# A fused attention stage in a Mamba, mixture-of-experts and attention block: x streamed in by chunks, the next layer norm and router logits made inside the attention loop

## The chip, the cores and the metric

The kernel runs on one core of a Trainium2 chip. The metric is the device time of one execution in microseconds (us), lower is better. The kernel before was timed three times: 2009.97, 2009.98 and 2013.05 us, median 2009.98 us.

## What is computed

The input is `u`, 2 sequences of 2048 tokens with 256 features, float32. Four residual layers follow one another, and each gets a layer norm of its input:

```
x = x + mamba_mixer(layernorm(x))
x = x + experts(layernorm(x))        # router over 8 experts, top 2, gated FFN of width 512
x = x + attention(layernorm(x))      # has a second layer norm of its own, with weight and bias
x = x + experts(layernorm(x))        # the same weights as above
```

The attention is peculiar. It attends over the two batch entries at the same position (`scores = einsum('ibnd,jbnd->ijbn')` over a leading axis of length 2), so a token of one sequence looks at itself and at the token at the same place of the other. There are 16 heads of 64 features. For each pair of tokens this is a softmax of two scores, so the work is almost all in the projections. Its residual branch adds to the normed x, and the layer as a whole adds to x.

## The kernel before

The 4096 tokens are 32 tiles of 128 tokens; a chunk is two tiles, the same 128 positions of both sequences, so there are 16 chunks. x lies in SBUF as `X` for the whole kernel. Tokens are on the partitions. Each engine has its own instruction stream written by hand, and the streams meet at semaphores; `barrier` (line 142) joins all five. The order of work on an engine is the order of the calls in its block.

The stages in order are: load x and the mixer's weights; the mixer; norm and router of the first expert layer; 71 expert tiles (`experts`, lines 597 to 765), whose results GpSimd adds by indirect DMA to `acc_dram`; the attention; norm and router of the second expert layer; 71 expert tiles again, added to `out`. The diff touches what lies from the end of the first expert pass to the start of the second.

**Start of the attention.** After the barrier SyncE loads all of x back from `acc_dram` in two DMAs of 2 MB (`load_x`, line 267), then, on the same queue, the five weight matrices of 1 MB each (lines 839 to 843) and the two small vectors of the inner layer norm (line 846). VectorE takes `bn_stats` of all 32 tiles (line 277), makes means and reciprocal roots for all of them at once (lines 234 to 260 and 1077 to 1086, with a square root on ScalarE at line 282), and norms chunk 0 (`normed`, line 1093). TensorE transposes it (`heads`, line 1696), ScalarE scales it (line 1356), VectorE forms the difference of the two sequences (line 1099), ScalarE rounds it (line 1365) and GpSimd makes the low half (`split`, line 1508). GpSimd also makes the low halves of the weights (`split_weights`, line 1502). Matrix products are made as three products of rounded halves (`split_matmul`, lines 226 to 228).

**The attention loop.** One pass of `att` handles one chunk in two halves of 8 heads. On TensorE its order is

```
project q0,q1,kd (half 0) | att_out(c-1, 0) | project vd | heads(c+1) | transposed(c-1, 1)
project q0,q1,kd (half 1) | att_out(c-1, 1) | project vd | transposed(c, 0)
```

VectorE forms products and sums of scores (`attend`, lines 1114 to 1137), the low half of the transposed outputs (`rest`, line 1106), the inner norm of the next chunk (line 1093), and for the chunk before it the residual (`residual_a`, lines 1149 and 1154; `residual_b`, line 1162) and its `bn_stats` (line 1167). ScalarE copies out of PSUM (lines 1371, 1378, 1394), and does the exponential (line 1387). GpSimd multiplies the output of the second sequence (`second_output`, line 1515) and splits the next chunk (line 1508). Bank 0 of PSUM serves `heads` and one half of `transposed`, so `heads(c+1)` waits until `rest(c-1, 0)` has read that bank.

**Norm and router before the second expert pass.** After the loop VectorE turns the statistics into reciprocal roots, a barrier follows, and then `norm_dve`, `norm_pe`, `norm_act` and `norm_sp` pass over the 16 chunks: norm (line 318), store of the normed rows to `xn_dram` (line 369), four transposes (line 341), copy (line 332), four small matmuls with the 8 columns of the router's weight (line 350). Beside it ScalarE's queue issues the load of the experts' second weight matrix `W2`, 4 MB, (line 1226) and of expert 7's first matrix (line 1231), ScalarE rounds W2 (`round_w2`, line 548) and VectorE makes its low half (`rest_w2`, line 553), both within the pass. Then `route_dve` (lines 428 to 539) makes the top two, the gates, the positions and the lists on VectorE, ending with `IDX` (line 539). SyncE loads the bias (line 563) and stores the gates (line 566). After the next barrier GpSimd gathers the first expert tile (lines 609 and 611).

Of the kernel before, what the change touches and what calls it, by code (L numbers as in the profile page):

```python
# [33 lines left out]
MASKED = -1.0e30  # L34

# [11 lines left out]
def hybrid_block(nc: bass.Bass, u, w_in, conv_w, conv_b, dt_bias, a_log, d_skip, norm_w, w_mix_out,  # L47
# [8 lines left out]
    with ctx:  # L56
# [94 lines left out]
        loaded_x, reloaded_x = ([sem(f"{n}{b}") for b in range(2)] for n in ("loaded_x", "reloaded_x"))  # L151
# [268 lines left out]
        norm_f = [Norm(f"f{f}", G["XNB"], G["XT"], wr8, MEAN, RSTD, False, True) for f in range(2)]  # L420

        def route_dve(dve, st, f):
# [5 lines left out]
            st(dve.tensor_tensor(v3(sc), v3(BK[2][:, 0:NQ * E]), repeat(ROUTE_B[:, 0:E], NQ), ALU.add))  # L428
# [76 lines left out]
            for stored in norm_f[f].st:  # L505
                dve.wait_ge(stored, 16 * (NC // 4))
# [47 lines left out]

        def route_act(act, f):
            act.wait_ge(R[f]["exp_in"], 1)
            act.activation(G["W"], G["W"], ACT.Exp).then_inc(R[f]["exp_out"], 1)

        def route_sp(sp, f):

            for b in range(2):
                sp.wait_ge(stored_x[b], 16 * (f + 1))
# [24 lines left out]
        def experts(eng_name, eng, st, f, acc):  # L587
# [198 lines left out]
        PRD = take(2 * HF).rearrange("p (b n) -> p b n", b=2)  # L786
        XTA = ktake(3 * D)
        XTAv = XTA.rearrange("p (b k t) -> p b k t", b=3, k=KD)
        XTH, XTL = (rounded(n, "KEEP", (3 + 6 * i) * D, 6 * D).rearrange("p (s n) -> p s n", s=2)
                    for i, n in enumerate(("ATT_X_HI", "ATT_X_LO")))  # L790
        ktake(12 * D)
        KDF, VDF = ktake(HF), ktake(HF)
        WOVH, WOVL = (rounded(n, "KEEP", ktake.at[0] + i * KD * D, KD * D) for i, n in enumerate(("ATT_OV_HI", "ATT_OV_LO")))
        ktake(2 * KD * D)
        WVR = W1[:, (E - 1) * KD * 2 * HF:]
        OA = ktake(2 * HF).rearrange("p (b n) -> p b n", b=2)
# [3 lines left out]
            "w0", "w1", "w2", "w3", "w_hi", "w_lo", "xh", "tr", "xt", "xd", "xth", "split", "kd", "vd", "q0", "q1", "w4", "ov", "ov_hi", "ov_lo", "ov_used",  # L800
            "kds", "vds", "prod", "sin", "sexp", "spr", "out0", "out1", "otr", "oth", "ot", "po", "x3")}
# [7 lines left out]
        def _(sp):  # L809
# [22 lines left out]
            norm_sp(sp, norm_f[0], [lambda: None, store_sum])  # L832
# [4 lines left out]
            load_x(sp, acc_dram, reloaded_x)  # L837
            for s in range(3):
                sp.dma_start(weight(WRAW, s).rearrange("p (k n) -> p k n", k=KD),
                             w_qkv[s].rearrange("(k p) n -> p k n", p=P)).then_inc(A[f"w{s}"], 16)  # L840
            sp.dma_start(weight(WRAW, 3).rearrange("p (k n) -> p k n", k=KA),
                         w_att_out.rearrange("(k p) n -> p k n", p=P)).then_inc(A["w3"], 16)
            sp.dma_start(WVR.rearrange("p (k n) -> p k n", k=KA),
                         w_v_rows.rearrange("(k p) n -> p k n", p=P)).then_inc(A["w4"], 16)
            for s, src in enumerate((ln_w, ln_b)):
                sp.dma_start(LNWB[:, s], src.rearrange("(k p) -> p k", p=P), allow_slow_non_contiguous=True).then_inc(A["w2"], 16)
            second_route(sp)
            barrier(sp)
            norm_sp(sp, norm_f[1])
            store_x(out, 1)  # L850
# [6 lines left out]
        def _(dve):  # L857
# [206 lines left out]
            norm_dve(dve, norm_f[0], [lambda: residual(4, 6), second_half])  # L1064
            rest_w2(dve, 0)
            dve.wait_ge(norm_f[0].pj, NC)
            route_dve(dve, st, 0)
# [6 lines left out]
            stats(dve, reloaded_x)  # L1074
            rstd_steps(dve, st, 5)

            st(dve.tensor_scalar(TMP[2][:, :], VARE[:, :], -EPS, None, ALU.add))
            st.after()
            st(dve.tensor_tensor(TMP[2][:, :], TMP[2][:, :], RSTD[:, :], ALU.mult))
            st.after()  # L1080
            st(dve.tensor_tensor(TMP[2][:, :], TMP[2][:, :], RSTD[:, :], ALU.mult))
            st.after()
            st(dve.tensor_scalar(VARE[:, :], TMP[2][:, :], EPS, None, ALU.add))
            st.after()
            root(dve, st, 6, VARE, RST2)
            st(dve.tensor_tensor(RST2[:, :], RST2[:, :], RSTD[:, :], ALU.mult))
            st.clear()

            def normed(c):
                for b in range(2):  # L1090
                    q = 2 * c + b
                    need(dve, A["tr"], c)
                    dve.tensor_scalar(XH[:, b], Xv[:, ds(q, 1), :], MEAN[:, ds(q, 1)],
                                      RST2[:, ds(q, 1)], ALU.subtract, ALU.mult).then_inc(A["xh"], 1)
# [46 lines left out]
            def combine():  # L1141
# [3 lines left out]
            def residual_a(c):  # L1145

                for b in range(2):
                    q = 2 * c + b
                    st(dve.tensor_scalar(XR[:, b], Xv[:, ds(q, 1), :], MEAN[:, ds(q, 1)], RSTD[:, ds(q, 1)],
                                         ALU.subtract, ALU.mult))  # L1150
                for b in range(2):
                    q = 2 * c + b
                    st.after(st.n - 1)
                    st(dve.tensor_tensor(XR[:, b], XR[:, b], Xv[:, ds(q, 1), :], ALU.add))
                st.after()

            def residual_b(c):
                added = []
                dve.wait_ge(A["po"], 4 * c + 4)
                for b in range(2):  # L1160
                    q = 2 * c + b
                    added.append(st(dve.tensor_tensor(Xv[:, ds(q, 1), :], XR[:, b], BK[6][:, b * D:(b + 1) * D],
                                                      ALU.add)))
                for b in range(2):
                    q = 2 * c + b
                    st.after(added[b])
                    dve.bn_stats(STv[:, ds(q, 1), :], Xv[:, ds(q, 1), :]).then_inc(A["x3"], 1)
# [4 lines left out]
            def att(c, first=False, last=False):  # L1172
                if not first:
                    rest(c - 1, 0)
                if not last:
                    normed(c + 1)
                attend(c, 0, nothing if first else lambda: residual_a(c - 1))
                if not last:
                    difference(c + 1)
                if first:  # L1180
                    combine()
# [4 lines left out]
            normed(0)  # L1186
            difference(0)
            att(0, first=True)
            with dve.Fori(1, NC - 1) as c:
                att(c)  # L1190
            att(NC - 1, last=True)
            rest(NC - 1, 0)
            rest(NC - 1, 1)
            residual_a(NC - 1)
            residual_b(NC - 1)
            dve.wait_ge(A["x3"], NQ)
            rstd_steps(dve, st, 7)
# [12 lines left out]
        def _(act):  # L1210
# [13 lines left out]

            def load_w2(f):
# [3 lines left out]
            def load_w1(first):  # L1229
                for e in range(first, E):  # L1230
                    act.dma_start(W1v[:, e], w1[e].rearrange("(k p) n -> p k n", p=P)).then_inc(loaded_w1, 16)
# [612 lines left out]
```

## Time and profile before

| | us |
|---|---|
| median of three runs | 2009.98 |
| the profiled execution, as timed | 2005.89 |
| its span in the trace | 2004.1 |
| TensorE busy (share of the span) | 1727.6 (86%) |
| VectorE busy | 1271.2 (63%) |
| ScalarE busy | 732.3 (37%) |
| GpSimd busy | 677.1 (34%) |
| end of the first expert pass to the first projection of the attention | 1089 to 1129 |
| attention loop to its last matmul | 1129 to 1483 |
| norm before the second expert pass | 1487 to 1544 |
| its router | 1544 to 1585 |

The first five rows of engine times come from the page of the profile, the last four from its timeline, in us from the start of the span. Busy time of TensorE counts overlapping matmuls once; a stretch in which all five engines are little busy is one in which they wait for each other or for a DMA.

### The profile page before, as it was taken

What the parts mean: (1) busy time and instruction counts of PE and PEld (TensorE: products, weight loads), DVE (VectorE), ACT (ScalarE), POOL (GpSimd) and SP (SyncE); (2) the same over time, 40 slices, a digit from 0 to 9 for tenths busy, and PEclk for the clock granted to TensorE, in tenths of its full rate; (3) what the DMA queues carried; (4) which work ended last, traced back from release to release, by engine and by line L of the source; (5) the groups of instructions that cost most, each with busy time, mean ns of one, the idle gap of its engine ahead of it and who ended that gap; (6) DMA issues with size and microseconds to landing.
All of it is one profiled execution on the core that took longest, in us unless ns stands there. A gap on an engine that the chain in (4) does not pass through costs nothing. (4 is left out here: it accounts for less than half of the span.)

```text
span 2004.1 us, 33225 instructions
## 1 busy us (share of the span) xinstructions
PE 1727.6 (86%) x9112; PEld 1308.6 (65%) x9113; DVE 1271.2 (63%) x2505; ACT 732.3 (37%) x1454; POOL 677.1 (34%) x788
## 2 busy tenths in 40 slices
PE   3789999999835799999995499999967599999997
PEld 3777787778634566666663388888857466666664
DVE  5477767676667666666664576666654766666664
ACT  2377876776512122222221333323313022222221
POOL 2233323332300255555552412122100055555554
PEclk9999998899855799999998699999985599999999
DMA  4000000000086123332324300000027122322232
GB/s 139 1 1 0 0 0 0 0 0 0 0 314 212 22 48 48 48 46 47 48 47 106 108 1 0 0 0 0 0 100 256 35 46 47 47 47 47 48 48 38
DMA packets 79635, 100.00 MB, mean 50 GB/s; under 512 B 17488, under 2 KB 70992, under 8 KB 79088
## 3 DMA queue, kind: packets, MB, share of 16 engines
q0 software_dynamic: 27408, 38.22, 12.0%
q1 hardware_dynamic: 41232, 41.42, 6.2%
q10 hardware_dynamic: 10960, 19.92, 2.7%
q8 instruction: 18, 0.29, 0.1%
q14 instruction: 17, 0.14, 0.0%
HBM read 63.50 MB, written 36.05 MB: 50 GB/s over the span
## 5 line engine op out<-in xcount | busy, mean ns | idle before, releaser
L642 PE MATMUL BK<-W,KEEP 128*128 x1136 | 546.7, 604 | 2.4 <-ACT KEEP L668 2.4
L642 PEld LDWEIGHTS BK<-W,KEEP 128*128 128x128 f32 x1136 | 196.2, 192 | 152.5 <-issue 145.1
L677 ACT ACTIVATE HIDDEN_HI<-BK 128x512 fp32r<-128x512 f32 x142 | 84.8, 597 | 468.3 <-PE BK L652 468.3
L933 DVE SCALAR_TENSOR_TENSOR PHASE<-PHASE 128x256 f32<-128x256 f32 x288 | 133.9, 531 | 102.2 <-ACT PHASE L1247 102.2
L609 POOL COPY IDC<-IDX 128x1 int32 (+1 forms) x142 | 103.7, 730 | 259.5 <-SPq L145 239.8
L226 PE MATMUL BK<-W_HI,HIDDEN_HI 128*128 x568 | 171.9, 303 | 3.3 <-DVE HIDDEN_LO L742 3.3
L228 PE MATMUL BK<-W_HI,HIDDEN_LO 128*128 x568 | 159.7, 281 | 0.0
L227 PE MATMUL BK<-W_LO,HIDDEN_HI 128*128 x568 | 159.4, 281 | 0.0
L611 POOL DMA_INDIRECT KEEP<-xn_dram,IDC x142 | 143.3, 1009 | 41.9 <-POOL IDC L609 41.9
L684 DVE COPY GATE<-KEEP 128x1 f32 x142 | 21.8, 154 | 192.4 <-PE BK L642 192.4
L693 DVE TENSOR_TENSOR KEEP<-BK,X 128x512 f32<-128x512 f32 x142 | 98.3, 692 | 70.8 <-PE BK L642 70.8
L1476 POOL TENSOR_TENSOR PHASE<-PHASE 128x512 f32<-128x512 f32 x32 | 41.4, 1295 | 256.5 <-ACT PHASE L1293 256.5
L622 POOL DMA_INDIRECT out<-KEEP,IDC x71 | 114.0, 1606 | 37.2 <-POOL IDC L620 37.2
L1515 POOL TENSOR_TENSOR KEEP<-KEEP,PHASE 128x512 f32<-128x512 f32 x32 | 39.5, 1234 | 257.3 <-PE BK L1722 149.3
L668 ACT ACTIVATE KEEP<-BK 128x256 f32<-128x256 f32 x142 | 54.6, 385 | 195.4 <-PE BK L630 195.4
L622 POOL DMA_INDIRECT acc_dram<-KEEP,IDC x71 | 113.2, 1594 | 35.5 <-POOL IDC L620 35.5
L652 PEld LDWEIGHTS BK<-CST,KEEP 128*128 128x128 f32 x568 | 71.0, 141 | 74.4 <-issue 74.4
L620 POOL COPY IDC<-IDX 128x1 int32 (+1 forms) x142 | 25.8, 181 | 266.1 <-DVE KEEP L706 261.3
L698 DVE SCALAR_TENSOR_TENSOR KEEP<-KEEP,GATE 128x512 f32<-128x512 f32 x142 | 106.7, 752 | 12.8
L226 PEld LDWEIGHTS BK<-W_HI,HIDDEN_HI 128*128 128x128 f32 x568 | 107.3, 189 | 5.5 <-issue 5.5
L689 DVE TENSOR_TENSOR HIDDEN_LO<-BK,HIDDEN_HI 128x512 fp32r<-128x512 f32 x140 | 96.8, 692 | 21.4 <-ACT HIDDEN_HI L677 12.9
L226 PE MATMUL BK<-ATT_W_HI,ATT_X_HI 128*128 128x512 f32 x256 | 105.4, 412 | 5.4 <-POOL ATT_X_LO L1508 5.4
(267 smaller groups left out, 4377.8 us busy)
## 6 DMA issues: line engine op xcount, KB each, us to landing
W<-in_w ACTq DMA_DIRECT2D x9, 1024.0 KB, 17.2
PHASE<-in_w ACTq DMA_DIRECT2D x2, 4096.0 KB, 16.9
xn_dram<-KEEP SPq DMA_DIRECT2D x32, 256.0 KB, 5.7
X<-in_b SPq DMA_DIRECT2D x2, 4096.0 KB, 12.8
X<-in_u SPq DMA_DIRECT2D x2, 2048.0 KB, 12.4
acc_dram<-X SPq DMA_DIRECT2D x2, 2048.0 KB, 10.4
X<-acc_dram SPq DMA_DIRECT2D x2, 2048.0 KB, 11.1
out<-X SPq DMA_DIRECT2D x2, 2048.0 KB, 10.4
```

The costliest lines, as they stand in the source:

```text
L226: pe.matmul(out, hi, w_hi, start=start, stop=False)
L227: pe.matmul(out, hi, w_lo, start=False, stop=False)
L228: return pe.matmul(out, lo, w_hi, start=False, stop=stop)
L609: st(eng.tensor_copy(IDC[:, p:p + 1], IDX[:, ds(t, 1)]))
L611: eng.indirect_dma_start(out=XG[:, p, :], out_offset=None, in_=xn_dram, in_offset=bass.IndirectOffsetOnAxis(ap=IDC[:, p:p + 1], axis=0)).t ...
L622: eng.indirect_dma_start(out=acc, out_offset=bass.IndirectOffsetOnAxis(ap=IDC[:, 2 + p:3 + p], axis=0), in_=YO[:, p, :], in_offset=None, c ...
L642: i = eng.matmul(BK[2 * p + n][:, :], XTF[:, p, k, :], W1v[:, ds(e, 1), k, n * HF:(n + 1) * HF], start=k == 0, stop=k == KD - 1)
L677: eng.activation(HTH[:, p], BK[5][:, :], ACT.Copy).then_inc(r["hth"], 1)
L689: eng.tensor_tensor(HTL[:, 1 - p], BK[5][:, :], HTH[:, 1 - p].bitcast(f32), ALU.subtract).then_inc(r["ht"], 1)
L693: eng.tensor_tensor(HB[:, p], BK[2 * p + 1][:, :], B1[:, ds(e, 1), HF:2 * HF], ALU.add).then_inc(r["hb"], 1)
L698: eng.scalar_tensor_tensor(HB[:, p], HB[:, p], GATE[:, p:p + 1], HA[:, p], ALU.mult, ALU.mult).then_inc(r["gated"], 1)
L933: ins = dve.scalar_tensor_tensor(ACC[:, m], XB[:, m, :, s:s + P], CW[:, m, s:s + 1], ACC[:, m], ALU.mult, ALU.add)
```

## The change

Four things are done, all between the two expert passes.

- **x is streamed.** SyncE loads x in 16 chunk DMAs of 256 KB, four of them ahead, and announces each on `x_here`. The five weight matrices of the attention move from SyncE's queue to ScalarE's. The two small vectors stay on SyncE, behind the first four chunks and the clearing of the router's semaphores. When a chunk is finished SyncE stores its x to `out` and its normed rows to `xn_dram` (`store_chunk`).
- **Statistics three chunks ahead, on VectorE alone.** `spreads` takes `bn_stats` and `bn_aggr` of chunk c+3 (before attention) and of chunk c-1 (after attention); `scales` makes the reciprocal roots of both by an integer shift and three Newton steps, without ScalarE's square root. For chunks 0 to 2 this happens ahead of the loop.
- **The loop ends with norm and logits of the finished chunk.** ScalarE takes over the inner norm (`normed`), the residual (`residual`) and the norm of chunk c-2 (`next_normed`), and copies its transposes and logits. TensorE gets `next_transposed(c-2)` and `logits(c-2)` (4 transposes, 4 small matmuls) in the second half of each pass from c = 2 on, and both for the last two chunks after the loop. `heads(c+1)` moves up to right behind `project q0,q1,kd`, ahead of `att_out(c-1, 0)`. The separate pass of the norm is gone.
- **Loads on SP.** W2, expert 7's first matrix and the biases B2 are now loaded by SyncE after the barrier that ends the attention. `round_w2` follows the router's exponential on ScalarE, and `rest_w2` follows `route_dve` on VectorE.

The diff, cut to its core:

```diff
 def route_dve(dve, st, f, logits, rows_stored):
-    st(dve.tensor_tensor(v3(sc), v3(BK[2][:, 0:NQ * E]), ...))
+    st(dve.tensor_tensor(v3(sc), v3(logits), ...))
...
 # SyncE
-load_x(sp, acc_dram, reloaded_x)
-for s in range(3): sp.dma_start(weight(WRAW, s)..., w_qkv[s]...)       # and w_att_out, w_v_rows
+for c in range(4):
+    load_chunk(c)
+second_route(sp)
+for s, src in enumerate((ln_w, ln_b)):
+    sp.dma_start(LNWB[:, s], ...).then_inc(A["lnwb"], 16)
+for c in range(NC):
+    sp.wait_ge(x_loaded[c % 4], 16 * (c // 4 + 1))
+    sp.sem_inc(A["x_here"], 1)
+    if c + 4 < NC:
+        load_chunk(c + 4)
+    if c >= 5:
+        store_chunk(c - 5)
+for c in range(NC - 5, NC):
+    store_chunk(c)
 barrier(sp)
-norm_sp(sp, norm_f[1])
-store_x(out, 1)
+load_w2(sp, 1)
+load_w1(sp, E - 1)
 route_sp(sp, 1)
...
 # VectorE
-stats(dve, reloaded_x)
-rstd_steps(dve, st, 5)
+def spreads(c):
+    before, after = c + 3 < NC, c >= 1
+    if before:
+        dve.wait_ge(A["x_here"], c + 4)
+    for n, (there, q) in enumerate(((before, 2*c + 6), (before, 2*c + 7), (after, 2*c - 2), (after, 2*c - 1))):
+        if there:
+            st(dve.bn_stats(LNS[:, n], Xv[:, ds(q, 1), :]))
+    st.after()
+    for n, there in enumerate((before, before, after, after)):
+        if there:
+            st(dve.bn_aggr(LNV[:, n], LNS[:, n]))
+    st.after()
+    ...
+def scales(c):
+    dve.wait_ge(A["spread"], c + 4)
+    st(dve.tensor_single_scalar(bits, LNW.bitcast(i32), 1, ALU.arith_shift_right))
+    st.after()
+    st(dve.tensor_scalar(bits, bits, -1.0, RSQRT_BITS, ALU.mult, ALU.add))
+    for n in range(3):
+        st.after()
+        st(dve.tensor_tensor(LNT, LNP, LNP, ALU.mult))
+        st.after()
+        st(dve.scalar_tensor_tensor(LNT, LNT, -0.5, LNW, ALU.mult, ALU.mult))
+        st.after()
+        st(dve.scalar_tensor_tensor(r if n == 2 else LNP, LNT, 1.5, LNP, ALU.add, ALU.mult))
+    ...                                  # RSTD, and two products for the biases LNN
 def att(c, first=False, last=False):
     if not first:
         rest(c - 1, 0)
-    if not last:
-        normed(c + 1)
-    attend(c, 0, nothing if first else lambda: residual_a(c - 1))
+        scales(c - 1)
+    attend(c, 0, nothing)
     ...
-    attend(c, 1, nothing if first else lambda: residual_b(c - 1))
+    attend(c, 1, nothing if first else lambda: residual(c - 1))
+    spreads(c)
...
+rest(NC - 1, 0); scales(NC - 1); rest(NC - 1, 1); residual(NC - 1); spreads(NC); scales(NC)
 barrier(dve)
-norm_dve(dve, norm_f[1])
-rest_w2(dve, 1)
-dve.wait_ge(norm_f[1].pj, NC)
-route_dve(dve, st, 1)
+dve.wait_ge(A["logits_out"], NC)
+route_dve(dve, st, 1, LOGITS, ...)
+rest_w2(dve, 1)
...
 # ScalarE: order of one pass
+transposed(c-1,0), kd_copy(c,0), heads(c+1), normed(c+2), residual(c-1), exps(c,0), vd_copy(c,0),
+transposed(c-1,1), round_heads(c+1), next_normed(c-2), kd_copy(c,1), next_transposed(c-2),
+exps(c,1), vd_copy(c,1), logits(c-2)
...
 # TensorE
 def att(c, par, first=False, last=False, second=False):
     project(c, par, 0, slice(0, 3))
+    if not last:
+        heads(c + 1)
     if not first:
         att_out(c - 1, 1 - par, 0)
     project(c, par, 0, slice(3, 4))
-    if not last:
-        heads(c + 1)
     ...
     project(c, par, 1, slice(0, 3))
+    if third:
+        next_transposed(c - 2)
     if not first:
         att_out(c - 1, 1 - par, 1)
     project(c, par, 1, slice(3, 4))
+    if third:
+        logits(c - 2)
     transposed(c, 0)
...
+next_transposed(NC - 2); logits(NC - 2); next_transposed(NC - 1); logits(NC - 1)
 barrier(pe)
-norm_pe(pe, norm_f[1], BK[2])
 route_pe(pe, 1)
```

## Rows read from the trace of the kernel before

**Rows 1.** The page: its first line.
```profile
span 2004.1 us, 33225 instructions
```

**Rows 2.** Windows by stage: PE, PEld, DVE, ACT, POOL busy (count), clock, DMA share, GB/s.
```profile
1151.00:1458.00 307.00, 295.55 (x1743) 256.25 (x1741) 212.06 (x532) 94.60 (x187) 62.94 (x44) 1.00 0.00 0
...
1488.00:1544.00 56.00, 40.24 (x192) 39.37 (x192) 20.05 (x36) 17.71 (x21) 0.00 (x0) 0.50 0.76 261
```

**Rows 3.** Timeline at the attention's start: start, duration, engine, line, [idle before].
```profile
1089.10 2.43 SPq L267 DMA_DIRECT2D X<-acc_dram  x2
...
1097.83 5.33 DVE L277 BATCH_NORM_STATS2 STATS<-X  x16 [17.69 <-DMA X<-acc_dram]
...
1108.11 8.96 POOL L1502 TENSOR_TENSOR ATT_W_LO<-PHASE,ATT_W_HI 128x2048 fp32r<-128x2048 f32 x2 [25.40 <-ACT ATT_W_HI L1344]
...
1112.61 4.53 DVE L235 TENSOR_TENSOR TMP<-STATS 128x32 f32<-128x32 f32 x1
...
1119.03 0.19 DVE L256 TENSOR_TENSOR TMP<-TMP,VARE 128x32 f32<-128x32 f32 x1
1119.25 0.18 DVE L258 TENSOR_SCALAR TMP<-TMP 128x32 f32<-128x32 f32 x1
...
1129.03 0.80 PE L226 MATMUL BK<-ATT_W_HI,ATT_X_HI 128*128 128x512 f32 x1 [4.39 <-POOL ATT_X_LO L1508]
```

**Rows 4.** DMA issues by line: count, KB each, median us to landing.
```profile
PHASE<-in_ln_w SPq DMA_DIRECT2D x1, 1.0 KB, 9.4
```

**Rows 5.** Waits within 1151 to 1458: total us, times, longest.
```profile
DVE PHASE L1114 <- ACT KEEP L1371: 57.4, 29, 2.5
...
DVE ATT_O_LO L1106 <- ACT ATT_O_HI L1394: 19.6, 14, 1.4
...
DVE KEEP L1137 <- PE BK L1722: 10.7, 14, 0.8
PE BK L1722 <- ACT KEEP L1356: 8.9, 12, 0.8
```

**Rows 6.** Timeline of one pass of the loop.
```profile
1298.03 1.29 DVE L1114 TENSOR_TENSOR PHASE<-BK,KEEP 128x512 f32<-128x512 f32 x2 [2.51 <-ACT KEEP L1371]
...
1301.54 0.60 ACT L1378 ACTIVATE KEEP<-BK 128x512 f32<-128x512 f32 x1 [0.28 <-PE BK L228]
...
1301.57 0.75 DVE L1167 BATCH_NORM_STATS2 STATS<-X  x2
...
1303.05 1.54 POOL L1515 TENSOR_TENSOR KEEP<-KEEP,PHASE 128x512 f32<-128x512 f32 x1 [7.04 <-DVE PHASE L1133]
...
1303.76 1.29 DVE L1106 TENSOR_TENSOR ATT_O_LO<-BK,ATT_O_HI 128x512 fp32r<-128x512 f32 x2
...
1306.40 0.40 PE L226 MATMUL BK<-ATT_OV_HI,ATT_X_HI 128*128 128x512 f32 x1
...
1312.72 1.02 ACT L1356 ACTIVATE KEEP<-BK,PHASE 128x256 f32<-128x256 f32 x2
...
1322.92 0.60 ACT L1378 ACTIVATE KEEP<-BK 128x512 f32<-128x512 f32 x1 [0.27 <-PE BK L228]
```

**Rows 7.** Timeline from the loop's end through norm and router.
```profile
1482.83 0.75 DVE L1162 TENSOR_TENSOR X<-PHASE,BK 128x256 f32<-128x256 f32 x2 [1.36 <-PE BK L228]
...
1487.46 2.67 DVE L318 TENSOR_SCALAR KEEP<-X,MEAN,RSTD 128x256 f32<-128x256 f32 x8 [0.32 <-POOLq L145]
...
1508.28 0.91 PEld L341 LDWEIGHTS BK<-CST,KEEP 128*128 128x128 f32 x4
...
1511.83 1.72 PE L350 MATMUL BK<-WR,KEEP 128*128 128x8 f32 x8
...
1529.29 8.90 DVE L553 TENSOR_TENSOR W_LO<-PHASE,W_HI 128x2048 fp32r<-128x2048 f32 x4 [1.52 <-ACT W_HI L548]
...
1543.80 0.42 DVE L428 TENSOR_TENSOR KEEP<-BK,ROUTE_B 128x256 f32<-128x256 f32 x1 [5.61 <-PE BK L350]
...
1584.84 0.18 POOL L609 COPY IDC<-IDX 128x1 int32<-128x1 int32 x1 [111.38 <-SPq L145]
```

More of the change, by code:

```diff
@@ L1084, in _ @@
[L1084 to L1094, printed above, removed]
+            def spreads(c):
+                before, after = not isinstance(c, int) or c + 3 < NC, not isinstance(c, int) or c >= 1
+                if before:
+                    dve.wait_ge(A["x_here"], c + 4)
+                for n, (there, q) in enumerate(((before, 2 * c + 6), (before, 2 * c + 7), (after, 2 * c - 2),
+                                                (after, 2 * c - 1))):
+                    if there:
[5 more added lines that the diff above has]
+                st.after()
+                if before:
+                    st(dve.tensor_scalar(LNW[:, 4:6], LNV[:, 0:2, 1], 1.0 + EPS, EPS * EPS, ALU.mult, ALU.add))
+                dve.tensor_scalar(LNW[:, 0:4], LNV[:, :, 1], EPS, None, ALU.add).then_inc(A["spread"], 1)
@@ L1394, in transposed, with att @@
                     act.activation(OTH[:, b], BK[7 - 7 * b][:, :], ACT.Copy).then_inc(A["oth"], 1)
-            def att(c, s, first=False, last=False):
+            def att(c, s, first=False, last=False, second=False):
+                third = not first and not second
                 if not first:
@@ L1399, in att @@
                 kd_copy(c, 0)
+                if not last:
+                    heads(c + 1)
+                if not (isinstance(c, int) and c + 2 >= NC):
+                    normed(c + 2)
+                if not first:
+                    residual(c - 1)
                 exps(c, 0)
                 vd_copy(c, 0)
-                if not last:
-                    heads(c + 1)
-                if not last:
-                    round_heads(c + 1, 1 - s)
                 if first:
@@ L1756, in att_out, with next_transposed, logits, att @@
                     i.then_inc(A["po"], 1)
-            def att(c, par, first=False, last=False):
+            def next_transposed(c):
+                pe.wait_ge(A["xn"], c + 1)
+                need(pe, A["logits_out"], c)
+                for j in range(2 * KD):
+                    i = pe.transpose(BK[5][:, j * P:(j + 1) * P], XN[:, j // KD, (j % KD) * P:(j % KD + 1) * P], ident)
+                i.then_inc(A["xn_tr"], 1)
+            def logits(c):
+                pe.wait_ge(A["xn_t"], c + 1)
+                for b in range(2):
+                    for k in range(KD):
+                        i = pe.matmul(BK[5][:, b * E:(b + 1) * E], XNT[:, b * KD + k, :], wr8[:, k, :],
+                                      start=k == 0, stop=k == KD - 1)
+                i.then_inc(A["logits"], 1)
+            def att(c, par, first=False, last=False, second=False):
+                third = not first and not second
                 project(c, par, 0, slice(0, 3))
+                if not last:
+                    heads(c + 1)
                 if not first:
@@ L1762, in att @@
                 project(c, par, 0, slice(3, 4))
-                if not last:
-                    heads(c + 1)
                 if first:
@@ L1769, in att @@
                 project(c, par, 1, slice(0, 3))
+                if third:
+                    next_transposed(c - 2)
                 if not first:
@@ L1772, in att @@
                 project(c, par, 1, slice(3, 4))
+                if third:
+                    logits(c - 2)
                 transposed(c, 0)
```

243 lines of the change are left out of this document (158 added, 85 removed).

## The prediction

> **What bounds the kernel now.** I read the stages first, in the windows and the timeline, because a share over the whole span mixes a stage that TensorE fills with one in which everybody waits. Three stretches lie between the expert passes.
>
> The start runs from SyncE's first load at 1089.10 to the first projection at 1129.03 [rows 3]: 40 us in which TensorE has next to nothing. VectorE sits idle 17.69 us until x has landed at 1097.83, needs all tiles' statistics before it norms the first one, and is then held by `L235`, a sum of 32 columns that took 4.53 us beside GpSimd's weight splits (8.96 us for two, from 1108.11).
>
> The loop is TensorE's. It is busy 295.55 of 307 us at a granted clock of 1.00, which is 2.4 GHz [rows 2], and its largest wait there is 8.9 us, for the ScalarE copy of `heads` ahead of `transposed` [rows 5]. Two equal copies of neighbouring chunks stand at 1301.54 and 1322.92 [rows 6]: 21.38 us per chunk. VectorE is busy 212.06 us of the 307, so 14.8 us per chunk (the window holds 307 / 21.38 = 14.36 chunks).
>
> Norm and router follow. The last residual starts at 1482.83, the norm pass at 1487.46, the router at 1543.80, and GpSimd's first gather step stands at 1584.84 [rows 7]. In the norm pass the clock is 0.50, 1.2 GHz [rows 2].
>
> **The change, part by part,** against the profiled execution's span of 2004.1 us [rows 1].
>
> (a) *Start.* Only chunk 0 must land before statistics begin. 2 MB had landed 8.7 us after the issue [rows 3]; 256 KB should need half of it. But SyncE announces it after four loads, the clearing of semaphores and the two vector loads, say at 1096. Each of three chunks then costs VectorE four statistic instructions, about 1.3 us, and a root of some 14 small dependent steps at the 0.22 us between `L256` and `L258` [rows 3], 3.1 us: with waits 5 us each, so 15 us, to 1111. ScalarE waits for the two vectors, whose landing took 9.4 us [rows 4]: issued at about 1095, there at 1104. It then rounds a weight, norms, rounds the next one, and GpSimd splits both (4.5 us each) before it splits chunk 0: to about 1116. VectorE's third root falls beside these splits and is held by them as `L235` was. After it come difference, rounding and split, some 3.5 us. I take the first projection at 1120, **-9 us**. Bounds: -13 if VectorE isn't held, -2 if weights or vectors land late, since the five weight loads and the chunk loads start together now. One rule speaks against this part. The Trainium skill (DMA: Bandwidth & Descriptors, section "Issuing engines are not separate DMA queues") says that DMAs of all issuers run on the same 16 engines and that another issuer saves only the time to issue. By it the move to ScalarE's queue alone would give nothing, and the gain must come from the order and the size of the x loads; no row here separates the two.
>
> (b) *Loop, TensorE.* The wait for `heads` goes: 8.9 us over 14.36 chunks plus small change, 0.6 to 0.7 us per chunk. Added are four transposes and four matmuls of 8 columns. In the norm pass at 1.2 GHz the four transposes take 0.91 us of weight loads and the eight records of `L350` (one chunk's worth; each of its four matmuls shows as two) 1.72 us [rows 7]; at 2.4 GHz half of it, 0.45 and 0.86. That is +1.3 us for each of 14 chunks.
>
> (c) *Loop, VectorE and ScalarE.* VectorE loses the inner norm, the residual's two steps and the old statistics, four pairs at 0.75 us [rows 6], 3.0 us. It gains four `bn_stats` (1.4), four `bn_aggr`, which no row shows (0.1 us each if they overlap like independent small ones, 0.4 if they cost a `bn_stats`; I take 0.2, since they read six numbers), two sums and the root (3.1): 5.7 us, net +2.7. ScalarE gains six activations at about 0.5 us (two in 1.02 [rows 6]) and two copies, 3.9 us per chunk; it is busy 6.6 of 21.4 us and has room. What decides is where these lie. `spreads` stands ahead of `rest(c-1, 0)`, and `heads(c+1)`, now earlier, shares bank 0 with it. Today `rest` ends 1303.76 + 1.29 = 1305.1, 7.0 us behind `L1114` at 1298.03; with +2.9 us of `spreads` and -0.7 us of old statistics it ends at 1307.2 or so. TensorE would reach `heads` where it starts the `OV` products today, 1306.40 [rows 6], plus the 1.3 us of (b), 1307.7. That leaves half a microsecond; I charge 0.2 us per chunk for the passes that miss. `scales` delays the first half's `attend` by 3 us, but its results are wanted by `transposed(c, 0)` at the end of the pass, and the rounding of the next chunk as late: hidden. The stores of finished chunks and the x loads run beside a loop whose DMA share is 0.00 [rows 2]: hidden.
>
> (b) and (c) together: 14 x (-0.7 + 1.3 + 0.2) = **+11 us**. Bounds 0 (small matmuls cheaper, nothing missed) and +26 (1 us missed per chunk beyond it).
>
> (d) *Tail.* Today the last residual at 1482.83 leads to the barrier's end at 1487.46, 4.7 us after TensorE. Now residual, two `bn_stats`, aggregate and root, 5 us; two activations 1.0; transposes 1.1; copy 0.7; logits 1.8; copy 0.4; barrier 0.3: 10.4 us. **+6 us** (bounds +3 and +9).
>
> (e) *Norm pass.* From 1487.46 to 1543.80 [rows 7]: **-56.3 us**. Its norm, transposes and logits are paid in (b), (c) and (d).
>
> (f) *W2's low half* stood within that pass. Now it follows `IDX` on VectorE, ahead of the barrier: 8.90 us [rows 7] in the open, **+8.9 us**. Router itself: 1543.80 to 1584.84, unchanged 41 us. Under it SyncE's queue must move 4 + 1 + 1 + 4 MB and the gates; at the 261 GB/s of the norm window [rows 2] that is 40 us of the 50 available: hidden, with up to +10 if the gates land last.
>
> Sum: -9 + 11 + 6 - 56.3 + 8.9 = -39.4. Span 1964.7, and with the 1.8 us that the profiled execution has outside its span, 1966.5. That execution was 4 us faster than the median of 2009.98; the same step from the median gives 1970.6. I say **1968**.
>
> **Rivals.**
>
> *The early transposes wait.* If `bn_aggr` costs 0.4 us or `rest` comes later, each pass loses 1 us more: +14, 1982. For it: the slack of half a microsecond. Against: ScalarE's part of that chain is short.
>
> *The second input's port.* `L235` shows that a VectorE sum of two SBUF tensors can stand still while GpSimd works, and GpSimd works about 4.4 us per chunk (two times 1.25 and 1.85). The roots add eleven such steps per chunk. Were they held for most of that, `rest` and `attend` come 2 us later in each pass: +28, 1996. Against it: `scales` runs some 3 us after GpSimd's 1303.05 + 1.54 ended [rows 6]. The Trainium skill (SBUF — State Buffer, on the port pair shared by VectorE and GpSimd) calls it an exclusive lock for two-input operations, held for the whole instruction; the 4.53 us of `L235` agree.
>
> *The loop becomes a ring, slower than before.* VectorE's work of 14.8 + 2.7 us and its waits of today, (57.4 + 19.6 + 10.7) / 14.36 = 6.1 us [rows 5], make 23.6 us per chunk; with ScalarE's norm and residual ahead of the exponential, 2 us in the same chain, 25.6. If the waits stay whole, a chunk takes 25.6 for 21.38: +59 instead of +11, 2016. It beats the rest from 21.38 + 50.4 / 14 = 25.0 us per chunk. Against it: those waits are waits for TensorE, which shrink when VectorE is late.
>
> *The queue comes last.* W2 or the gates land after `rest_w2`: +10, 1978.
>
> *A better start and no misses:* 1956.
>
> **Chances.** Forecast 0.60, early transposes 0.14, port 0.06, ring 0.08, queue 0.06, better 0.06. The forecast's bounds of (a), (b) and (d) reach about 12 us to either side; to leave out no more than the ring, the port and a little more, the range is 1953 to 1988. Faster by over 0.2% (4 us, about what a measurement of this kernel can tell from no change) has 0.90, slower 0.08, within it 0.02.
>
> **What would show it.** In the changed profile: first projection near 1120; 22.2 us between equal instructions of neighbouring chunks; no wait of TensorE above 0.5 us in a pass; `L553`'s counterpart in the open for 8.9 us behind `IDX`; the router's first sum some 10 us after the last large matmul. The prediction is wrong if the chunk takes over 24 us, if VectorE's small steps read microseconds beside GpSimd, or if the barrier ahead of the experts waits for SyncE.

## The result and the profile after

The changed kernel takes 1960.41 us (median of four executions, 1955.33 to 1965.26) against 2010.53 us for the kernel before on the same chip: a ratio of 0.9748, 95% interval 0.9713 to 0.9783. On another chip it was run again beside the last three experiments: 1963.66 us (1955.48 to 1966.58) against 2003.35 us, ratio 0.9784 (0.9752 to 0.9817). The forecast was 1968 us, range 1953 to 1988.

The page of the profile after, its head and sections 1 and 2 [answers to rows 1]:

```profile
span 1963.5 us, 33484 instructions
...
PE 1714.9 (87%) x9112; PEld 1295.0 (66%) x9113; DVE 1275.2 (65%) x2718; ACT 780.6 (40%) x1560; POOL 675.1 (34%) x788
...
PEclk9999889988865599999999699999996699999999
```

**A yardstick.** All kernels of this study have the same code up to the first expert pass, yet in their profiled executions SyncE's first action in the attention stands at anything from 1081.35 to 1097.02 us; the kernel before has it at 1089.10 [rows 3], this one at 1095.48. The difference lies in stages that nobody changed, and it is as large as the spread of the timed executions (1955 to 1966). The expert pass behind takes the same: 2004.1 - 1584.84 = 419.3 us before, 1963.5 - 1544.09 = 419.4 us after. So terms are read from here on as **stage**: from SyncE's first load of the attention to the first gather step of the second expert pass. Before it is 1584.84 - 1089.10 = 495.74 us [rows 3, 7], after 1544.09 - 1095.48 = 448.61 us, **-47.1 us**; in the second profile of the changed kernel it is 448.37. The sum had said -39.4.

Windows of the kernel after: the start, the loop's window of [rows 2], twelve passes of the loop, and norm's tail with the router (columns as there); the second block is the kernel before in the same twelve passes:

```profile
1095.00:1125.00 30.00, 1.32 (x5) 0.95 (x6) 11.28 (x63) 11.02 (x11) 11.23 (x4) 0.50 0.78 263
1151.00:1458.00 307.00, 305.75 (x1871) 266.97 (x1870) 236.95 (x748) 144.66 (x290) 61.42 (x42) 1.00 0.09 29
1170.00:1440.00 270.00, 269.96 (x1657) 235.83 (x1656) 209.60 (x665) 128.46 (x258) 53.37 (x37) 1.00 0.09 29
1494.00:1545.00 51.00, 17.41 (x68) 15.42 (x68) 47.14 (x86) 7.83 (x6) 0.63 (x2) 0.50 0.59 209
```

```profile
1170.00:1440.00 270.00, 261.13 (x1548) 226.93 (x1548) 187.34 (x476) 81.83 (x162) 53.69 (x37) 1.00 0.00 0
```

TensorE is now busy 305.75 of 307 us in the loop where it was 295.55, and 269.96 of 270 in the twelve passes, where it was 261.13; the DMA share there rose from 0.00 to 0.09.

Timeline of the start, kernel after (the rows of `L1126` and `L1155` are the first and last of one root of three):

```profile
1095.48 2.17 SPq L864 DMA_DIRECT2D X<-acc_dram  x4
1099.69 0.37 SPq L878 DMA_DIRECT2D PHASE<-in_ln_w  x1
1100.73 0.75 DVE L1126 BATCH_NORM_STATS2 PHASE<-X 128x6 f32<-128x256 f32 x2 [5.13 <-SPq L881]
...
1104.29 0.17 DVE L1155 TENSOR_SCALAR RSTD<-KEEP 128x2 f32<-128x2 f32 x1
...
1111.71 1.91 ACT L1404 ACTIVATE ATT_W_HI<-PHASE 128x2048 fp32r<-128x2048 f32 x1 [28.44 <-DMA PHASE<-in_ln_b]
...
1113.77 9.18 POOL L1611 TENSOR_TENSOR ATT_W_LO<-PHASE,ATT_W_HI 128x2048 fp32r<-128x2048 f32 x2 [24.68 <-ACT ATT_W_HI L1404]
...
1117.34 1.23 DVE L1164 TENSOR_TENSOR KEEP<-KEEP 128x256 f32<-128x256 f32 x1 [5.20 <-ACT KEEP L1453]
...
1124.76 0.80 PE L227 MATMUL BK<-ATT_W_HI,ATT_X_HI 128*128 128x512 f32 x1 [8.93 <-POOL ATT_X_LO L1617]
```

Chunk 0 is announced 5.2 us behind the first load, VectorE has finished all three roots at 1112.1, and ScalarE stands still until the two small vectors have landed at 1111.71. From there the path is ScalarE's rounding, GpSimd's two splits (9.18 us) and its split of the chunk. VectorE isn't on it: its difference ends at 1118.57 and ScalarE's rounding of the chunk at 1119.44, 3.5 us before GpSimd is free.

One pass of the loop, kernel after, and the waits of twelve passes (1170 to 1440):

```profile
1300.47 1.40 DVE L1126 BATCH_NORM_STATS2 PHASE<-X 128x6 f32 x4
1301.91 0.38 DVE L1130 BATCH_NORM_AGGREGATE PHASE<-PHASE 128x2 f32<-128x6 f32 x4
...
1303.02 1.29 DVE L1171 TENSOR_TENSOR ATT_O_LO<-BK,ATT_O_HI 128x512 fp32r<-128x512 f32 x2 [0.46 <-DVE PHASE L1133]
1304.36 0.66 PE L1805 MATMUL BK<-CST,PHASE 128*128 128x128 f32 x4
...
1312.06 1.27 DVE L1164 TENSOR_TENSOR KEEP<-KEEP 128x256 f32<-128x256 f32 x1
```

```profile
ACT KEEP L1468 <- PE BK L229: 53.6, 25, 3.6
...
DVE PHASE L1179 <- ACT KEEP L1468: 23.3, 12, 2.1
...
ACT PHASE L1411 <- DVE KEEP L1158: 14.9, 12, 1.3
...
PEld BK L1805 <- DVE ATT_O_LO L1171: 3.9, 11, 0.5
```

`L1171` is `rest`, `L1805` the transposes of `heads(c+1)`: they wait for `rest` in every pass, for 3.9 / 11 = 0.35 us. The wait is that of the weight load (PEld); no wait of TensorE's matmuls stands in the list. The wait for ScalarE's copy of `heads` [rows 5] has gone. Equal instructions of neighbouring chunks stand 21.85 us apart (`L1805` at 1304.36 and 1326.17 gives 21.81); the same measure gives 21.36 before. This distance is called the period below.

The loop's end, kernel after [answers to rows 7]:

```profile
1484.52 0.75 DVE L1211 TENSOR_TENSOR X<-PHASE,BK 128x256 f32<-128x256 f32 x2 [2.61 <-PE BK L229]
...
1489.07 1.09 ACT L1427 ACTIVATE KEEP<-X,KEEP 128x256 f32<-128x256 f32 x2 [2.18 <-DVE KEEP L1158]
...
1492.01 1.87 PE L1878 MATMUL BK<-WR,KEEP 128*128 128x8 f32 x8 [0.69 <-ACT KEEP L1434]
...
1494.21 0.42 DVE L429 TENSOR_TENSOR KEEP<-PHASE,ROUTE_B 128x256 f32<-128x256 f32 x1 [5.18 <-POOLq L146]
...
1503.52 19.38 SPq L578 DMA_DIRECT2D xn_dram<-KEEP  x2
...
1535.10 8.90 DVE L553 TENSOR_TENSOR W_LO<-PHASE,W_HI 128x2048 fp32r<-128x2048 f32 x4
...
1544.09 0.18 POOL L621 COPY IDC<-IDX 128x1 int32<-128x1 int32 x1 [68.62 <-SPq L146]
```

SyncE's last issue, the gates, blocks its queue for 19.38 us, but ends at 1522.9, 12 us before the router does. `rest_w2` stands in the open between router and gather.

| term | from ... to | before | after | measured | forecast |
|---|---|---|---|---|---|
| (a) | first load to first projection | 39.93 | 29.28 | -10.65 | -9 |
| (b), (c) | to the last residual, called loop below | 353.80 | 359.76 | +5.96 | +11 |
| (d) | to the norm pass before, to the router after | 4.63 | 9.69 | +5.06 | +6 |
| (e) | norm pass | 56.34 | none | -56.34 | -56.3 |
| router | to the start of `IDX` | 40.71 | 40.78 | +0.07 | 0 |
| (f) | `IDX` to the first gather step | 0.33 | 9.10 | +8.77 | +8.9 |
| sum | | 495.74 | 448.61 | -47.13 | -39.4 |

### The profile page after: what moved, and what is told of

It reads as the page before. It is cut to its first block and busy times, and to the rows that moved or that the text cites. A ratio compares the mean times of both kernels' runs of the same rounds, so it can differ in the third digit from the quotient of the medians.

```text
span 1963.5 us, 33484 instructions
## 1 busy us (share of the span) xinstructions
PE 1714.9 (87%) x9112; PEld 1295.0 (66%) x9113; DVE 1275.2 (65%) x2718; ACT 780.6 (40%) x1560; POOL 675.1 (34%) x788
## 5 line engine op out<-in xcount | busy, mean ns | idle before, releaser
L701 DVE TENSOR_TENSOR HIDDEN_LO<-BK,HIDDEN_HI 128x512 fp32r<-128x512 f32 x140 | 96.8, 692 | 21.5 <-ACT HIDDEN_HI L689 12.9
## 6 DMA issues: line engine op xcount, KB each, us to landing
X<-in_u SPq DMA_DIRECT2D x2, 2048.0 KB, 12.5
acc_dram<-X SPq DMA_DIRECT2D x2, 2048.0 KB, 10.4
```

The costliest lines, as they stand in the source:

```text
L701: eng.tensor_tensor(HTL[:, 1 - p], BK[5][:, :], HTH[:, 1 - p].bitcast(f32), ALU.subtract).then_inc(r["ht"], 1)
```

## The experiments

Each changes the kernel after in one place. Where a single execution stands behind a number it is read from the stage, its parts or the chunk period, which agree within 0.3 us between the two profiles of the unchanged kernel after; the total can't carry it. These are `logits_twice` (1980.48 us in all), `heads_back` (1978.86), `stats_extra` (1970.86), `rest_first` (1961.43), `rest_first_extra` (1967.99), `vectors_first` (1971.20) and `vectors_and_split` (1955.00).

**W2's low half behind the barrier** (`w2_behind_gather`). VectorE makes it after the last barrier, and the experts wait for it on a semaphore of its own.

```diff
-            rest_w2(dve, 1)
             barrier(dve)
             dve.wait_ge(loaded_b, 64)
+            rest_w2(dve, 1)
```

> VectorE makes the low half of W2 for the second expert pass behind the barrier instead of ahead of it; TensorE waits for it ahead of its first down projection. Theory (the 8.9 us stand in the open): in the changed kernel GpSimd's first gather step follows IDX by 8.9 us; here it follows at once, VectorE's 8.9 us fall under the gather and the first tile's up projections, in which it sat idle 9.03 us in the kernel before, and the time falls by 8 to 9 us. Rival (the queue comes last): the gates' store on SyncE's queue lands late, and the barrier waits for it instead; the first gather comes 0 to 4 us sooner. Second rival (shared port): VectorE's two-input subtractions of 2.3 us each hold GpSimd's first copies and descriptor writes, and half of the gain is lost.

Measured: 1955.97 us (1949.58 to 1957.36), ratio to the kernel before 0.9739 (0.9694 to 0.9784), which its total can't tell from the change's 0.9748 (0.9713 to 0.9783); the stage can. The gather starts 0.33 us behind `IDX` instead of 9.10, and the stage is 439.63 us, 9.0 less. Not all of it is kept. GpSimd's first two gathers now run beside VectorE's subtraction and take 2.5 times as long:

```profile
1535.09 2.55 POOL L626 DMA_INDIRECT KEEP<-xn_dram,IDC  x1 [0.59 <-POOL IDC L624]
...
1539.23 2.76 POOL L626 DMA_INDIRECT KEEP<-xn_dram,IDC  x1 [0.28 <-POOL IDC L624]
...
1545.72 0.97 POOL L626 DMA_INDIRECT KEEP<-xn_dram,IDC  x1 [0.50 <-POOL IDC L624]
```

In the kernel after they take 1.05 and 1.00 us. The first transposes of the gathered rows come 5.2 us behind the gather step instead of 3.34, so 7.1 us of the 9.0 remain; that part of the stated rival came true. Term (f) is a cost of placement, as forecast.

**The added TensorE work twice** (`logits_twice`): each pass makes the four transposes and four small matmuls of the finished chunk two times over, into the same places.

```diff
-                for j in range(2 * KD):
+                for j in [*range(2 * KD)] * 2:
...
-                for b in range(2):
+                for b in [0, 1] * 2:
```

> Each chunk's four transposes and four router matmuls are issued twice, with the same result. Theory (the loop is TensorE's, and what it is given comes out one to one): the period of a chunk grows from 21.84 us by the price of a set, 0.43 us of transposes and 0.86 to 0.95 us of matmuls, so to 23.1 to 23.2 us. Rival (the sets lie in waits that TensorE has anyway, such as the wait ahead of the early transposes): the period grows by 0.5 us or less.

Measured: period 23.17 us, +1.32 per chunk; loop 379.60 us, +19.8. The transposes go from 0.60 us for four to 1.03 for eight, the matmuls from 0.95 to 1.85: 1.33 us more. This work lies whole on TensorE's path, at the price that (b) gave it.

**`heads` in its old place** (`heads_back`): on TensorE and ScalarE `heads(c+1)` goes back behind the second projection and the exponential.

```diff
                 project(c, par, 0, slice(0, 3))
-                if not last:
-                    heads(c + 1)
                 if not first:
                     att_out(c - 1, 1 - par, 0)
                 project(c, par, 0, slice(3, 4))
+                if not last:
+                    heads(c + 1)
```

> The transposes of the next chunk go back behind the second-half projection of the values, on TensorE and on ScalarE, as in the kernel before. Theory (moving them up removed the wait for ScalarE's copy, 0.7 us per chunk, and put 0.35 us of wait for VectorE's rest in its place): the period goes from 21.84 to about 22.2 us, and TensorE shows waits ahead of the transposes of the outputs again. Rival (the early place gives nothing, its own wait eats it): 21.84 us or less. If ScalarE, with its new norm behind the copy, is late, 22.5 us or more.

Measured: period 22.83 us, +0.98, stage +13.2. TensorE waits for ScalarE again, now longer than in the kernel before (8.9 over 12 waits [rows 5]):

```profile
PEld BK L1831 <- ACT KEEP L1453: 13.9, 12, 1.3
...
PE BK L1831 <- ACT KEEP L1453: 11.1, 12, 1.1
```

TensorE's matmuls wait 11.1 / 12 = 0.93 us here and waited 8.9 / 12 = 0.74 in the kernel before. Of what was expected, the 22.2 us didn't come, and the case "ScalarE is late, 22.5 us or more" did. A likely reason is that ScalarE now makes more activations in a pass, with the residual's two ahead of the copy; the run doesn't separate this. The early `heads` is worth 0.98 us per chunk in this kernel, more than the 0.74 us of wait that it removed in the old one.

**Four more `bn_stats` per pass** (`stats_extra`): each `bn_stats` of the loop is made twice, the second into scratch, about 1.4 us of VectorE ahead of `rest`.

```diff
                         st(dve.bn_stats(LNS[:, n], Xv[:, ds(q, 1), :]))
+                        st(dve.bn_stats(STv[:, n], Xv[:, ds(q, 1), :]))
```

> Every pass takes its bn_stats twice, the second four into an unused tile: 1.4 us more of VectorE ahead of rest, in each pass. Theory (the early transposes stand right behind rest, with no slack): the period grows by about 1.4 us, to 23.2 us, and the wait of TensorE for the low half of the outputs grows from 0.35 to 1.7 us. Rival (VectorE has slack): the period stays within 0.3 us of 21.84. Ring rival: more than 1.4 us, since everything behind it comes later too.

Measured: period 23.14, +1.29 us. The wait of the transposes for `rest` grew by as much:

```profile
PEld BK L1806 <- DVE ATT_O_LO L1172: 17.9, 11, 1.7
```

17.9 / 11 = 1.63 against 0.35 us, +1.28, and now the matmuls wait too (13.1 us over 11 waits). VectorE's work ahead of `rest` is on TensorE's path one for one. This is the edge that (c) named: the slack was guessed at half a microsecond and is 0.35 below zero at the weight load.

**`rest` first** (`rest_first`): the statistics go behind `rest(c-1, 0)`, ahead of the roots.

```diff
                     rest(c - 1, 0)
+                    need(dve, A["x3"], 2 * c - 2)
+                    spreads(c - 1)
                     scales(c - 1)
...
-                if not first:
-                    dve.wait_ge(A["x3"], 2 * c)
-                spreads(c)
```

> spreads moves behind rest(c-1, 0), to the head of the next pass. Theory (the wait of 0.35 us per pass ahead of the early transposes only delays a weight load, TensorE's matmuls never stop for it): the wait goes, and the period stays at 21.84 us within 0.1. Rival (that wait is paid): 21.5 us. Ring rival: the roots, now later, hold ScalarE's norm and exponential, and the period grows.

Measured: period 21.72, -0.13 us; loop 355.71, -4.1; stage 444.54. The wait of `L1805` has left the list and no wait of TensorE takes its place. Of its 0.35 us per pass a third came off the period in mid-loop: the theory (nothing, within 0.1 us) is missed by a little, and the rival (all of it, 21.5) by more. The rest of the 4.1 us lies at the ends: 1.5 us up to the transposes of the third pass, and 1.1 us behind the last ones. TensorE's busy time fills the twelve passes in both kernels, so a short delay of a weight load is hidden inside the busy time that the profile shows.

**Both of the last two** (`rest_first_extra`): `rest` first, and the four `bn_stats` more.

> The same order, and every bn_stats taken twice (1.4 us more of VectorE per pass, which cost 1.27 us per pass in the order of the change). Theory (VectorE's place in the order costs, not its load): the period is under 22.1 us. Rival (VectorE is full, a ring with its 16.8 us of work and its waits): 23 us or more, as with spreads ahead of rest.

Measured: period 22.38, +0.66 against `rest_first`. It lies between the theory (under 22.1) and the rival (23 or more): VectorE's statistics are off the path of `heads`, but half of what is added shows up elsewhere, at the transposes of the finished chunk, which wait for ScalarE's `next_normed`. ScalarE's inner norm in turn waits longer for VectorE's roots, 27.9 / 12 = 2.3 us where it was 12.0 / 12 = 1.0 in `rest_first`:

```profile
ACT PHASE L1413 <- DVE KEEP L1159: 27.9, 12, 2.7
...
PE BK L1873 <- ACT KEEP L1429: 5.4, 11, 0.8
```

So VectorE has some 0.7 us of slack per pass in that order, no more: the loop is near the point where roots, not `rest`, come last.

**The two vectors first** (`vectors_first`): SyncE loads them ahead of x.

```diff
+            for s, src in enumerate((ln_w, ln_b)):
+                sp.dma_start(LNWB[:, s], ...).then_inc(A["lnwb"], 16)
             for c in range(4):
                 load_chunk(c)
             second_route(sp)
```

> The two vectors of the inner layer norm are loaded ahead of the first four chunks and of the clearing of semaphores. In the changed kernel they are issued 4.2 us after the barrier and ScalarE waits for them until 16.2 us after it, while the first chunk's roots are ready at 9.0 us. Theory (the vectors set the start): ScalarE starts its first rounding about 4 us sooner, the first projection comes 25.3 us after the barrier instead of 29.3. Rival (the first weight matrix lands no sooner): under 1 us of gain.

Measured, and the theory fell: the first projection comes 33.0 us behind the barrier instead of 29.3. The vectors had landed 6.6 us behind the barrier, but x, issued 0.9 us later, was announced 10.3 us behind it instead of 5.2. The trace's DMA packets show how: SyncE's queue moved nothing from 2.5 to 5.0 us while ScalarE's moved the first weight, then came the four-byte packets of the second vector, and the chunk's first packet only at 5.4 us, where it stands at 1.0 in the kernel after. The weight and the vectors were both ahead of x; no run separates them. ScalarE didn't start with the vectors either, but at 1105.71, right behind its own last issue, which ended at 1105.61. And GpSimd's splits, now earlier, met VectorE's roots:

```profile
1107.77 4.49 POOL L1611 TENSOR_TENSOR ATT_W_LO<-PHASE,ATT_W_HI 128x2048 fp32r<-128x2048 f32 x1 [17.00 <-ACT ATT_W_HI L1404]
...
1108.39 3.89 DVE L1133 TENSOR_SCALAR PHASE<-PHASE 128x2 f32<-128x2 f32 x1
```

A step over two columns that takes 0.17 us elsewhere stood 3.89 us, till the split was through. With one more edit, the second weight split behind the chunk's (`vectors_and_split`), the stage did no better than the kernel after:

> The vectors first, and GpSimd splits the first chunk ahead of the second weight matrix. Theory (GpSimd's 9.2 us for two weight splits are the last cover of the start): the first projection comes 4 us earlier again, at about 21 to 22 us after the barrier, with a wait of TensorE of 0 to 2 us ahead of the projection kd. Rival (VectorE's difference, held by GpSimd's splits, and ScalarE's order set it): 1 us or less beyond the vectors first.

The first projection came at 28.6 us behind the barrier, 4.4 earlier than with the vectors alone but only 0.7 earlier than in the kernel after, where 21 to 22 were expected. The loop took 364.34 us, 4.6 more. TensorE waited 2.51 us for the postponed low half of the weight, and the granted clock, at 1.00 from 3.6 us behind the first projection, stood at 0.50 again from 10.4 to 13.9. Counted from the vectors' load, which is first here, the stage is 452.49, against 448.61.

**The weights back on SyncE's queue** (`weights_on_sync`): only the issuer changes.

```diff
             for c in range(4):
                 load_chunk(c)
+            for s in range(3):
+                sp.dma_start(weight(WRAW, s)..., w_qkv[s]...)       # and w_att_out, w_v_rows
             second_route(sp)
```

> The five weight loads go back to SyncE's queue, between the first four chunk loads and the two vectors; ScalarE issues none. Nothing else moves. Theory (the trace of the change: chunk 0 is announced 5.25 us behind the first load and the vectors 16 us behind it): the gain of the start comes from small x loads and from taking the square root away, and ScalarE's queue only lets the issues overlap. Then SyncE announces chunk 0 later by the five issues, and the vectors, which end the wait of ScalarE, come later by the same: five 1 MB issues took SyncE 8 to 9 us in the kernel before, so the first projection comes 33 to 38 us behind the first load instead of 29.3, and the time rises by 4 to 9 us on the stage. Rival (queue move worth nothing, since all issuers share the engines): first projection within 1 us of 29.3, stage 448.6 within 1 us. Second rival: with x alone in front on one queue, chunks land earlier than beside the weights and the start gets better, below 28.5.

Measured: first projection 37.93 us behind the first load, +8.65; stage 457.96. So 8.65 of the 10.65 us of (a) hang on the second issuer. SyncE's queue shows why:

```profile
1088.89 1.90 SPq L864 DMA_DIRECT2D X<-acc_dram  x4
1090.84 1.49 SPq L877 DMA_DIRECT2D PHASE<-in_w_qkv  x3
1092.37 0.72 SPq L879 DMA_DIRECT2D PHASE<-in_w_att_out  x1
1093.14 6.71 SPq L881 DMA_DIRECT2D W<-in_w_v_rows  x1
```

The fifth weight holds the queue for 6.71 us, and behind it wait the vectors (issued at 1101.86, 13.0 us behind the first load instead of 4.2) and the announcement of chunk 0 (VectorE starts at 15.4 us instead of 5.2). On ScalarE the same last issue takes 6.23 us, but in the kernel after nothing waits behind it. The transfers of x were not late: the first four chunks landed 2.7 to 5.7 us behind the first load, earlier than beside the weights of another queue (3.9 to 14.2), as the second rival had it, but the start got no better by it. The roots are again caught by GpSimd's splits: 3.79 and 4.35 us for two small steps.

The timed executions, 1964.88 us (1962.6 to 1971.81), stand only 1.2 us above the kernel after on the same chip. With 4 and 5 executions that spread over 9 and 11 us this difference and the 9.6 us of the stage are not in conflict, but the total alone would not have shown the cost.

**The version with both gains** (`both`: W2's low half behind the barrier, and `rest` first), beside the kernel after once more (`after_again`).

> Two edits together: W2's low half behind the last barrier, with the experts' own wait for it, and the statistics behind the rest of the first half in each pass instead of ahead of it. Theory: the two lie in different stretches and add up. Stage 448.6 - 9.0 + about 0 to 2 for gather descriptors held (read at the first expert tile) - 4.1 = 435 to 436 from the first load to the gather; against the changed kernel in the same call the time falls by 7 (W2, with the hold) + 4 = 11 us, ratio to it about 0.9944. Rival: what one gives the other takes (router's start held by late statistics at the loop's end, +0.4 as rest_first's tail of 9.68 against 9.35): 8 us or less.

> The changed kernel itself, as the yardstick of the other two on the same chip: 1955 to 1966 us, first projection 29.3 us behind the first load, 21.85 us per chunk, stage 448.6 us. If its stage differs by over 1 us between executions, differences of the single runs below that size say nothing.

Measured: 1951.2 us (1939.55 to 1956.82), ratio to the kernel before 0.9736 (0.9707 to 0.9765); the kernel after, on the same chip, 1963.66 us and 0.9784 (0.9752 to 0.9817). The stage is what was expected (435 to 436), and so is the time, nearly (11 us less). The medians stand 12.5 us apart, the stages 435.73 and 448.37, 12.6 us apart: what the two edits gave alone, 9.0 and 4.1, less half a microsecond. The two ratios' intervals overlap, and against the kernel before it does no better than `w2_behind_gather` did on its chip (0.9739); the stage, which can be read to 0.3 us, puts it 3.9 us ahead of that one.

## Why the prediction was right

The direction, the size and the place of each term came out; the sum fell short by 7.7 us, of which the loop has 5.0. In (a) the number is partly luck, since another engine's path came last than the one forecast.

- **(a) Start.** -9 forecast, -10.65 measured. The forecast ended on VectorE: third root, held by the splits, then difference, rounding and split. Measured, a group of statistics and root takes 3.8 us (1100.73 to 1104.52), not 5, and the three ended 1.6 us before the splits began, so the hold that I had charged fell on the difference alone (`L1164`, 1.23 us instead of 0.43) and off the path. What came last was the other chain of the forecast, vectors, rounding, GpSimd: its two splits ended 27.5 us behind the first load, where I had 26.9. The vectors landed 16.2 us behind the first load (1095.48 to 1111.71), 1.3 us later than forecast (1089.10 to 1104). The Trainium skill (DMA: Bandwidth & Descriptors, "Issuing engines are not separate DMA queues") says that another issuer saves only its time to issue, usually small beside the transfer. The sentence holds by its words and misled by its weight: `weights_on_sync` shows that the time to issue was 9.0 us on SyncE (1090.84 to 1099.85) and that announcement and vectors stood behind it. By my reading of it the queue move would have given nothing; it gave 8.65 us.
- **(b) TensorE's side of the loop.** Idle 11.45 of 307 us before and 1.25 after [rows 2 and the window above]: over 14.37 and 14.05 chunks 0.80 and 0.09 us. Busy 20.56 and 21.76 us per chunk. So the period changed by -0.80 + 0.09 + 1.20 = +0.49 us, where the sum had -0.7 + 0.2 + 1.3 = +0.8. The mis-sized ones are the idle time removed (I counted the one large wait and a rounded remainder), the miss, and 0.1 us of work. By `rest_first` 0.13 of the 1.20 us is miss that the busy time hides, so the miss was near the 0.2 charged and the work costs about 1.1 us when it is added; doubled, it costs 1.32. The difference is left open. One term was absent: 14 x 0.49 is 6.9 us, and the loop grew by 5.96. TensorE was at the low clock for the first 3.0 us of the projections where it had been for 6.1; with matmuls 0.43 us apart at that clock and 0.23 at the full one, 3.1 us less of it saves 1.4 us by estimate.
- **(c) VectorE's side.** `bn_aggr` costs 0.38 us for four, half of the 0.8 charged; all of `spreads` ahead of `rest` takes 2.55 us (1300.47 to 1303.02), where the forecast has 2.9, itself 0.3 above what its own terms add up to. VectorE's busy time rose from 14.76 to 16.86 us per chunk, 2.1 for 2.7. `rest` ends 9.7 us behind `attend`'s start of its pass (1294.62 to 1304.31), against 9.2 forecast, and comes late by 0.35 us, as "half a microsecond of slack, 0.2 charged" had drawn it: the margin was right to within its error, its sign was not. `stats_extra` shows it is the edge that decides.
- **(d) and (f)** measured +5.1 and +8.8 for +6 and +8.9. **(e)** is the row itself.
- **From span to time.** The stage says 7.7 us less than forecast and the median 7.6 us less than 1968. On the other chip the same stage goes with a ratio of 0.9784, which from 2009.98 would be 1966.6. How far the total agrees with the sum is a matter of some 5 us either way.

**The rivals.** *The early transposes wait*: the wait exists, at 0.35 us and not at 1, and the order that takes it away gives 4.1 us, of which 0.13 per pass in mid-loop. *The second input's port*: in the loop no root step was held (they take 0.17 us each), and the one step that was is `L1164`: 1268 ns on average over twelve passes where its counterpart of before took 425, since it now falls beside GpSimd's `second_output`; 0.84 us per chunk of VectorE, off the path. The mechanism is real and was shown at the start, in `vectors_first`, where the held step ends at 1112.28 and the split at 1112.26, and in `weights_on_sync`. The Trainium skill (SBUF — State Buffer, "SBUF: two separate sides") describes an exclusive lock for an operation with two SBUF inputs or in a two-port mode, held for the whole instruction; the 3.79 to 4.46 us of small steps beside splits of 4.5 us agree. Which of its two cases the `TENSOR_SCALAR` with one input is, no run shows. *The ring*: it didn't close. VectorE's wait for ScalarE's copy ahead of `attend` shrank from 57.4 to 27.3 us in the same window, as waits for TensorE do. *The queue last*: its end at 1522.9 leaves 12 us.

## What to carry to other kernels

A separate pass whose engines wait for each other at half the clock is worth folding into a loop that one engine fills, even if that engine pays for all the added work: 6 us of loop, 5 of tail and 9 of W2's low half, which the pass had hidden, bought 56. Look at what stands behind a DMA issue on its queue, not only at the transfer: here it was an announcement and two tiny loads. And measure such a change from one event at its start to one at its end, when the untouched stages move by more than the terms that are in question.

## What the runs showed of the hardware

- The last of five 1 MB loads held its issuing queue for 5.8 to 6.2 us on ScalarE (`vectors_first`, `vectors_and_split`, kernel after) and 6.71 on SyncE (`weights_on_sync`), and the gates' store, behind 10 MB of loads, for 19.38 us.
- In `vectors_first` a load of 256 KB was issued 0.9 us later than in the kernel after, behind two loads of 1 KB and beside another queue's 1 MB loads, and landed 10.2 us behind the barrier instead of 3.9.
- A `TENSOR_SCALAR` over two columns, with one tensor input, took 3.79 to 3.96 us beside a GpSimd subtraction of 4.5 us, 0.17 alone. The other way round, GpSimd's indirect gather took 2.55 and 2.76 us beside a VectorE subtraction (`w2_behind_gather`), 1.0 alone.
- TensorE's low clock in the first projections (granted clock 0.50, 1.2 GHz, matmuls of 0.63 us instead of 0.40) lasted from 1124.76 to 1127.87 in the kernel after and from 1129.03 to 1135.15 before, although it had been nearly idle in both (four transposes of 1.08 us in all, 10.0 and 5.5 us before the first projection).
